# Attention opening reordered, and split products that take all high parts first

### Which function is being tuned?

```python
def reference(x, f, stage, embed):                 # x, f: (32, 512, 512) fp32
    bias = embed[stage][..., None]                 # one number for each row of a batch
    q = x + bias
    attn = jnp.einsum('bsd,btd->bst', q, f)
    attn = jax.nn.softmax(attn, axis=-1)
    return x + jnp.einsum('bst,btd->bsd', attn, f)
```

### What was edited?

The first tile's bias gets a matmul of its own (plain fp32, without splitting the embedding), the other three tiles' bias another; the matmul for the rows of all batches moves behind scores 0. Two loads of queries are issued later, and ScalarE makes one small exponential before its loads of keys 1 to 3. The instructions of every engine for the first four steps are written out in a new order. In every product, in the loop too, the four high-by-high matmuls come first, and the waits for high parts, low parts and single chunks stand each before the matmul that needs it.

```diff
-LEAD_K_HI, LEAD_K_LO = 6, 5
+LEAD_K_HI, LEAD_K_LO = 5, 4
-FIRST_Q = 2
+FIRST_Q = 1
+OPENING = 4
...
-    onehot = sb("onehot", [STAGES, B], F32R)
-    embed_hi = sb("embed_hi", [STAGES, S], F32R)
-    embed_lo = sb("embed_lo", [STAGES, S], F32R)
+    onehot = sb("onehot", [STAGES, B])
...
@ sync
+            sp.dma_start(q_sb[:, 0, 0, :, :], x_t[0, :, 0, :, :]).then_inc(first_q_loaded[0], 16)
             sp.dma_start(embed_sb[:, :], embed).then_inc(embed_loaded, 16)
-            for j in range(C):
-                sp.dma_start(q_sb[:, 0, j, :, :], x_t[0, :, j, :, :]).then_inc(first_q_loaded[j], 16)
+            sp.dma_start(q_sb[:, 0, 1, :, :], x_t[0, :, 1, :, :]).then_inc(first_q_loaded[1], 16)
+            sp.wait_ge(first_k_loaded[2], 16)
+            sp.dma_start(q_sb[:, 0, 2, :, :], x_t[0, :, 2, :, :]).then_inc(first_q_loaded[2], 16)
+            sp.dma_start(q_sb[:, 0, 3, :, :], x_t[0, :, 3, :, :]).then_inc(first_q_loaded[3], 16)
             load(sp, k_sb[:, 1, :, :], f_t, 1, 0, k_loaded[1])
             sp.wait_ge(rows_ready, 1)
             sp.dma_start(scratch, rows_sb[:, :]).then_inc(rows_stored, 16)
             sp.wait_ge(exp_done, 1)
-            sp.wait_ge(klo_done, C)
             move_probabilities(0, 0)
...
             move_probabilities(0, 1)
             load(sp, v_sb[:, 1, :, :], f_p, 1, 0, v_loaded[1])
+            sp.wait_ge(klo_done, C)
             load_batch(0, 0)
...
@ gpsimd
+            add_bias(0, 1)
             add_bias(0, 2)
             low_values(0, 0)
             add_bias(0, 3)
             for n in range(1, C):
                 low_values(0, n)
-            run_steps(pool, step)
+            add_bias(0, 4)
+            add_bias(0, 5)
+            add_bias(0, 6)
+            low_values(0, 4)
+            add_bias(0, 7)
+            run_steps(pool, step, first=OPENING)
...
@ scalar
+            act.dma_start(k_sb[:, 0, 0, :], f_t[0, :, 0, :]).then_inc(first_k_loaded[0], 16)
+            act.wait_ge(probe_ready, 1)
+            act.activation(probe[:, :], probe[:, :], ACT.Exp).then_inc(probe_ready, 1)
+            for n in range(1, C):
                 act.dma_start(k_sb[:, 0, n, :], f_t[0, :, n, :]).then_inc(first_k_loaded[n], 16)
             load(act, v_sb[:, 0, :, :], f_p, 0, 0, v_loaded[0])
             high_keys(0, 0)
+            high_keys(0, 1)
             high_queries(0, 0)
             high_keys(0, 2)
+            act.wait_ge(bias_in_psum, 1)
+            act.activation(bias[:, 0, 1:, :], ps_bias[:, 1:, :], ACT.Copy).then_inc(bias_loaded[0], 16)
+            high_keys(0, 3)
             high_queries(0, 1)
+            high_values(0, 0)
             act.wait_ge(rows_in_psum, 1)
             act.activation(rows_sb[:, :], ps_rows[:B, :], ACT.Copy).then_inc(rows_ready, 1)
+            exponentials(0, 0)
             high_queries(0, 2)
+            high_values(0, 1)
+            high_queries(0, 3)
+            exponentials(0, 1)
...
+            exponentials(0, 3)
+            high_probabilities(0, 1)
+            high_queries(0, 5)
+            high_queries(0, 6)
+            high_keys(0, 8)
+            high_values(0, 4)
+            high_values(0, 5)
+            run_steps(act, step, first=OPENING)
...
@ vector
+            maximum(0, 2)
+            transpose_probabilities(0, 0)
+            low_keys(0, 4)
+            low_probabilities(0, 0)
+            maximum(0, 3)
...
+            low_queries(0, 4)
+            transpose_probabilities(0, 1)
+            inverse(0, 0)
+            inverse(0, 1)
+            inverse(0, 2)
+            result(0, 0)
+            low_probabilities(0, 1)
+            low_queries(0, 5)
+            run_steps(dve, step, first=OPENING)
...
@ tensor, scores
-                if not very_first:
-                    wait(pe, qlo_done, m, 8, c + 1)
-                    if c % C == 0:
-                        wait(pe, klo_done, m, 8, c + C)
+                def before(kind, n):
+                    if kind == "hi hi" and n == 0:
+                        wait(pe, qhi_done, m, 8, c + 1)
+                    if kind == "lo hi" and n == 0:
+                        wait(pe, qlo_done, m, 8, c + 1)
+                    if kind == "hi hi" and c % C == 0:
+                        wait(pe, khi_done, m, 8, c + n + 1)
+                    if kind == "hi lo" and c % C == 0:
+                        wait(pe, klo_done, m, 8, c + n + 1)
+                order = HH + LH + HL
+                if opening(m, c, 0):
+                    order = HH[:3] + LH[:3] + HH[3:] + LH[3:] + HL
...
@ tensor, values
-                wait(pe, plo_done, m, 8, c + 1)
-                if c % C == 0:
-                    wait(pe, vhi_done, m, 8, 4 * (b + 1))
+                def before(kind, n):
+                    if kind == "hi hi" and n == 0:
+                        wait(pe, phi_done, m, 8, c + 1)
+                    if kind == "lo hi" and n == 0:
+                        wait(pe, plo_done, m, 8, c + 1)
+                    if kind == "hi hi" and c % C == 0:
+                        wait(pe, vhi_done, m, 8, c + n + 1)
+                    if kind == "hi lo" and c % C == 0:
+                        wait(pe, vlo_done, m, 8, c + n + 1)
+                order = HH + LH + HL if opening(m, c, 0) else HH + HL + LH
...
@ tensor, start
             pe.wait_ge(idle_ready, 1)
             idle(5)
-            pe.wait_ge(embed_lo_done, 1)
+            pe.wait_ge(embed_loaded, 16)
+            pe.wait_ge(onehot_ready, 1)
...
+            pe.matmul(ps_bias0[:, :P], columns, embed_sb[:, :P], start=True, stop=True).then_inc(bias0_in_psum, 1)
+            pe.matmul(ps_bias[:, 1:, :], columns, embed_sb[:, P:], start=True, stop=True).then_inc(bias_in_psum, 1)
+            idle(1)
+            scores(0, 0)
+            pe.matmul(ps_rows[:B, :], onehot[:, :], embed_sb[:, :], start=True, stop=True).then_inc(rows_in_psum, 1)
+            run_steps(pe, step, first=1)
```

More of the change, by code:

```diff
@@ L72, in attention @@
     wrap = sb("wrap", [STAGES, B])
-    onehot = sb("onehot", [STAGES, B], F32R)
-    embed_hi = sb("embed_hi", [STAGES, S], F32R)
-    embed_lo = sb("embed_lo", [STAGES, S], F32R)
+    onehot = sb("onehot", [STAGES, B])
     own_i = sb("own_i", [STAGES, 1], I32)
     own_f = sb("own_f", [STAGES, 1])
-    idle_sb = sb("idle_sb", [P, S])
+    idle_sb = sb("idle_sb", [P, P])
+    probe = sb("probe", [1, 1])
     ps_s = [nc.alloc_psum_tensor(f"ps_s{n}", [P, S], F32) for n in range(4)]
@@ L82, in attention @@
     ps_pT = [nc.alloc_psum_tensor(f"ps_pT{n}", [P, C, P], F32) for n in range(2)]
-    ps_bias = ps_o[0]
+    ps_bias0 = ps_o[0]
+    ps_bias = ps_pT[0]
     ps_rows = ps_o[1]
@@ L93, in attention @@
     onehot_ready = sem("onehot_ready")
+    bias0_in_psum = sem("bias0_in_psum")
     bias_in_psum = sem("bias_in_psum")
+    probe_ready = sem("probe_ready")
     rows_in_psum = sem("rows_in_psum")
@@ L104, in attention @@
     x_loaded = [sem(f"x_loaded{n}") for n in range(2)]
-    embed_hi_done = sem("embed_hi_done")
-    embed_lo_done = sem("embed_lo_done")
     first_q_ready = sem("first_q_ready")
@@ L138, in exists, with opening @@
         return 0 <= UNROLL * m + c < N if isinstance(m, int) else True
-    def is_start(m, c, last):
+    def opening(m, c, last):
         return isinstance(m, int) and UNROLL * m + c <= last
@@ L260, in add_bias @@
                 b, j = c // C, c % C
-                if is_start(m, c, C - 1):
+                if opening(m, c, C - 1):
                     pool.wait_ge(bias_loaded[0], 16)
@@ L279, in step @@
             def step(m, c):
-                if not is_start(m, c + LEAD_V_LO, C - 1):
-                    low_values(m, c + LEAD_V_LO)
+                low_values(m, c + LEAD_V_LO)
                 add_bias(m, c + LEAD_BIAS)
+            add_bias(0, 1)
             add_bias(0, 2)
@@ L296, in high_queries @@
                     return
-                if is_start(m, c, FIRST_Q - 1):
+                if opening(m, c, FIRST_Q - 1):
                     wait(act, first_q_ready, 0, 0, c + 1)
@@ L344, in step @@
                 high_probabilities(m, c - LAG_PT)
[L345 to L350, removed]
-                high_queries(m, c + LEAD_Q_HI)
-                if not is_start(m, c + LEAD_V_HI, C - 1):
-                    high_values(m, c + LEAD_V_HI)
-            for n in range(C):
+                high_keys(m, c + LEAD_K_HI)
@@ L356, in _ @@
+                high_queries(m, c + LEAD_Q_HI)
+                high_values(m, c + LEAD_V_HI)
+            act.dma_start(k_sb[:, 0, 0, :], f_t[0, :, 0, :]).then_inc(first_k_loaded[0], 16)
+            act.wait_ge(probe_ready, 1)
+            act.activation(probe[:, :], probe[:, :], ACT.Exp).then_inc(probe_ready, 1)
+            for n in range(1, C):
                 act.dma_start(k_sb[:, 0, n, :], f_t[0, :, n, :]).then_inc(first_k_loaded[n], 16)
             load(act, v_sb[:, 0, :, :], f_p, 0, 0, v_loaded[0])
-            act.wait_ge(embed_loaded, 16)
@@ L359, in _ @@
```

(74 more changed lines are left out.)

### What did one profiled run look like?

How to read it: one execution, slowest core, us unless ns; L and a number is a source line. 1 busy time by engine, 2 the same in 40 slices (tenths; PEclk the granted TensorE clock), 3 DMA queues, 4 the chain that set the end, 5 groups by cost and what they waited for, 6 DMA issues and landing times.

```text
span 721.4 us, 11591 instructions
## 1 busy us (share of the span) xinstructions
PE 708.0 (98%) x3083; PEld 582.3 (81%) x3083; DVE 545.9 (76%) x905; ACT 366.8 (51%) x772; POOL 345.4 (48%) x260
## 2 busy tenths in 40 slices
PE   8699999999999999999999999999999999999997
PEld 5588888888888888888888888888888888888885
DVE  6678777778777777777787787887877787777864
ACT  5445545546545545554545554455554455455441
POOL 3546444446454455445455445455535465544520
PEclk9899999999999999999999999999999999999999
DMA  6998999999999999999999999999999999998834
GB/s 242 337 299 258 313 305 297 310 278 307 313 305 282 329 299 290 299 300 308 309 300 296 281 318 314 298 308 293 299 297 299 294 281 327 320 295 289 281 111 152
DMA packets 116006, 209.75 MB, mean 291 GB/s; under 512 B 12914, under 2 KB 78450, under 8 KB 99864
## 3 DMA queue, kind: packets, MB, share of 16 engines
q1 hardware_dynamic: 115272, 207.49, 93.4%
q10 hardware_dynamic: 720, 2.10, 0.8%
HBM read 142.36 MB, written 33.62 MB: 244 GB/s over the span
## 4 chain that ended last, share of the span: by engine, by line
PE 95%; DMA 2%; ACT 1%; SPq 1%; DVE 1%; POOL 0%; issue 0%; DVEq 0%; POOLq 0%
PE ps_o L494 48%; PE ps_s L494 47%; DMA q_sb<-in_x_t 1%; DMA bias<-bias_rows 1%; POOL q_sb L269 0%; SPq L177 0%; ACT v_hi L324 0%; DVE pT_lo L388 0%; ACT p_sb L339 0%; ACT pT_hi L332 0%; DVE o_sb L438 0%; SPq L231 0%; DVE ps_pT L426 0%; DVE negmax L410 0%; ACT q_hi L302 0%
## 5 line engine op out<-in xcount | busy, mean ns | idle before, releaser
L276 POOL TENSOR_TENSOR v_lo<-v_sb,v_hi 128x512 fp32r<-128x512 f32 x128 | 181.4, 1418 | 265.7 <-ACT v_hi L324 262.9
L269 POOL TENSOR_TENSOR q_sb<-q_sb,bias 128x512 f32<-128x512 f32 x126 | 168.1, 1335 | 87.5 <-DMA q_sb<-in_x_t 84.0
L494 PE MATMUL ps_o<-v_hi,pT_hi 128*128 128x512 f32 x512 | 200.6, 392 | 6.3 <-DVE pT_lo L388 6.2
L339 ACT ACTIVATE p_sb<-ps_s,negmax 128x512 f32<-128x512 f32 x128 | 87.5, 684 | 225.6 <-DVE negmax L410 225.6
L494 PE MATMUL ps_s<-k_hi,q_hi 128*128 128x512 f32 x512 | 200.3, 391 | 0.0
L494 PE MATMUL ps_o<-v_lo,pT_hi 128*128 128x512 f32 x512 | 200.2, 391 | 0.0
L494 PE MATMUL ps_o<-v_hi,pT_lo 128*128 128x512 f32 x512 | 200.1, 391 | 0.0
L494 PE MATMUL ps_s<-k_lo,q_hi 128*128 128x512 f32 x512 | 200.1, 391 | 0.0
L494 PE MATMUL ps_s<-k_hi,q_lo 128*128 128x512 f32 x512 | 199.9, 390 | 0.0
L410 DVE TENSOR_REDUCE negmax<-ps_s 128x1 f32<-128x512 f32 x128 | 88.0, 687 | 114.4 <-PE ps_s L494 114.4
L314 ACT ACTIVATE k_hi<-k_sb 128x512 fp32r<-128x512 f32 x128 | 80.1, 628 | 102.6 <-PE ps_s L494 99.8
(11 more groups left out here) (34 smaller groups left out, 295.5 us busy)
## 6 DMA issues: line engine op xcount, KB each, us to landing
pb_sb<-p_sb SPq DMA_DIRECT2D x512, 64.0 KB, 5.2
x_sb<-in_x SPq DMA_DIRECT2D x32, 1024.0 KB, 8.6
out<-o_sb SPq DMA_DIRECT2D x128, 256.0 KB, 8.8
k_sb<-in_fside_t SPq DMA_DIRECT2D x31, 1024.0 KB, 9.1
q_sb<-in_x_t SPq DMA_DIRECT2D x31, 1024.0 KB, 9.1
v_sb<-in_fside SPq DMA_DIRECT2D x31, 1024.0 KB, 8.8
bias<-bias_rows SPq DMA_DIRECT2D x31, 256.0 KB, 8.5
k_sb<-in_fside_t ACTq DMA_DIRECT2D x4, 256.0 KB, 6.0
```

The lines of the kernel that those rows point to most:

```text
L269: pool.tensor_tensor(tile, tile, rows, ALU.add).then_inc(q_ready, 1)
L276: pool.tensor_tensor(v_lo[:, half, n, :], v_sb[:, half, n, :], v_hi[:, half, n, :].bitcast(F32), ALU.subtract).then_inc(vlo_done, 1)
L339: act.activation(p_sb[:, c % 4, :], ps_s[c % 4][:, :], ACT.Exp, bias=negmax[:, c % 4:c % 4 + 1], accum_out=rowsum[:, c % 4:c % 4 + 1]).the ...
L494: last = pe.matmul(bank, lhs, rhs, start=(n == 0), stop=(n == len(terms) - 1))
```

### What were the times without the change?

| | before |
|---|---|
| median of 3 runs | 723.15 us (722.54 to 723.93) |
| the profiled execution: time, span | 723.16 us, 721.4 us |
| PE (TensorE matmul) busy | 708.0 us, 98% |
| DVE (VectorE) busy | 545.9 us, 76% |
| ACT (ScalarE) busy | 366.8 us, 51% |
| POOL (GpSimd) busy | 345.4 us, 48% |
| chain that ended last, PE's share | 95% |
| mean of one DVE result (o_sb<-ps_o,rowinv,x_sb) | 729 ns |
| mean of one DVE low part of the probabilities (pT_lo) | 690 ns |

### What was predicted before the run?

TensorE was taken to bound the kernel, so gains could come only from opening and end: 723.15 - 4.4 (opening) - 1.2 (end) = 717.5 us, range 714.5 to 720.5.

### Did it help?

The kernel needs nearly the same time, 0.33% less.

The changed kernel took 721.52 us (median of 7 runs, 719.46 to 722.76) beside 723.33 us for the kernel before (median of 7, 722.54 to 723.93): ratio 0.9967, 95% interval 0.9952 to 0.9982. So it is faster, by 1.8 us in the medians, about a third of the 5.6 us that were forecast; the ratio is not that of the two medians and stands for 2.4 us (1.3 to 3.5). Three of the seven times lie at 719.5 to 719.9 us and four at 721.5 to 722.8 us, so the median depends on which group the middle run falls into.

What follows compares the result with a forecast made beforehand.

Steps and rivals of the forecast that it cites:

- TensorE bounds the loop and the change leaves it alone: Away from both ends: products follow without idle time, 2.73 us for 12 matmuls, and no matmul is taken out.
- The fear that 672 more waits might cost 0.04 us each: Products over 32 batches: if every added wait were exposed, 744 us; chance of slower by over 0.2% 0.06.
- Values 0 would start some 5 us earlier: Opening: the chain from exponential 0 to values 0 is no longer held up; start some 5 us before 28.73, full clock.
- The x load would give part of it back: Opening, VectorE: result 0 waits for x near 32.8 us, values 1 ends near 35.1 instead of 39.5; 4.4 us gained.
- The end would give 1.2 us: End: two late values products start on the high part, not waiting 0.70 us for the low; 1.2 of 1.4 counted.
- The clock was left to the range: Opening: if the wait for x makes the clock fall again, 2.5 us is given back; covered only by the range.

### Why the prediction missed

The forecast was 717.5 us (714.5 to 720.5); 721.52 was measured. The direction and the mechanism that limits the gain were named, the size was wrong by a factor of three. The term that failed is the time at which the x load would land and free the low probabilities of tile 1.

**TensorE bounds the loop and the change leaves it alone.** Right: 2.72 us for 12 matmuls before and after. The fear that 672 more waits might cost 0.04 us each did not come true: with the new order and all the new waits inside the products, and the old opening, the kernel took 721.52 us, 2.0 under the kernel before.

**Values 0 would start some 5 us earlier.** Right: 24.05 instead of 28.73 us, 4.7 earlier, and 22.8 to 24.6 in three more kernels with this opening.

**The x load would give part of it back, with x landing near 32.8 and values 1 ending near 35.1, so that 4.4 us are kept.** This term failed. The mechanism is the one that was forecast: VectorE's order puts result 0, which needs x, ahead of low probabilities 1, and TensorE waits for those. But x landed at 36.02, 3.2 us later than reckoned, and values 1 ended at 38.80, 3.7 us late (another 0.44 of it because its last four matmuls took 1.35 us and not 0.91). Before, it had ended at 39.77, so 0.97 us was left, and the slow clock of scores 5 (4.18 us instead of 2.72, granted clock 0.59 and 0.56) took that too. The 3.2 us have two halves.
- The load was issued at 24.66, not at 23.0. I took the start of the opening to be a little earlier than before; it was later. Scores 0 began at 9.60 instead of 9.08, and the bias rows' matmul, 0.97 us from start to start of the next, now stands between scores 0 and scores 1. ScalarE's exponential 0 stood behind the copy of those rows and ran at 16.45 instead of 15.15; SyncE issues the probability moves and, behind them, x only after it.
- The transfer took 11.4 us, not the 9.8 of the kernel before. Two more executions with this opening and this order of loads show 10.6 and 9.6 us, one with the old opening 9.7, and with two loads of 1 MB fewer ahead of it 6.9. One number from one trace was carried over where the same order gives 9.6 to 11.4.

These figures are of the slowest of seven executions, and a part of them belongs to it. In the profile of the kernel with low probabilities 1 ahead of result 0, whose instructions are the same up to that point, x was issued at 23.47 and landed near 34.1 us; with the new opening and the old products it was issued at 24.55 and landed at 34.14. So the landing was 1.3 to 3.2 us later than the 32.8 reckoned; where it fell in the other six executions of the changed kernel is not known.

**The main cause of the small gain** is this one wait of TensorE, 3.57 us inside values 1, for low probabilities that VectorE makes only behind a result that needs the late x load. It was shown by removing it: with low probabilities 1 and low queries 5 put ahead of result 0, and nothing else altered, the changed kernel took 718.46 us (717.95 to 719.26), 3.1 less than 721.52. With the x load issued ahead of the loads of values 1 and keys 2 instead, it took 719.16 (718.23 to 720.50). With the new opening alone and the old products the kernel took 723.47 us beside 723.5 before: with this wait in it the opening is worth nothing that can be measured (within about 1 us). The new order inside the products, with the old opening, gives 2.0 us in the medians, as much as the whole change.

**A wait that was not counted.** Scores 4 waited 1.96 us in the changed kernel. The bias row of batch 1 goes by way of rows, store, load and GpSimd, and GpSimd waited 3.1 us for that load. Values 0 had moved forward; this path had moved back, as GpSimd could start on it at 26.58 us and before at 24.88. The chain of waits does not run through it, since values 1 had to wait for x anyway.

**The whole opening, in the profiled executions.** By the chain of waits values 2 starts at 42.49 us before and at 42.98 after. The 0.49 us are made up as follows: scores 1 starts 1.55 us later (15.76, not 14.21); idle time is 5.53 instead of 6.15 us, 0.62 less; the seven products from scores 1 to scores 5 would take 19.04 us at 2.72 each, and what they took above that, at the lower clock and in the slower first steps behind a wait, is 2.65 us (42.98 - 15.76 - 5.53 - 19.04) instead of 3.09 (42.49 - 14.21 - 6.15 - 19.04), 0.44 less. 1.55 - 0.62 - 0.44 is 0.49. That execution was 1.24 us slower than the median, so by the medians this stretch kept an estimated 0.9 us (723.33 - 721.52, less the 0.89 of the end), where 4.4 were forecast.

**The end would give 1.2 us.** It gave 0.89: from the start of scores 127 to the end of the last product 14.50 us before, 13.61 after. The low part's 0.70 us had been counted as time in which TensorE stands still, twice. In the trace before, TensorE was still busy with the product ahead for most of it: the two late products started 0.24 and 0.25 us later than the next step would have come (708.97 behind a matmul at 708.50, 714.92 behind one at 714.44, at 0.23 us a step), and most of the rest is that the first step of three of the last four products takes 0.32 to 0.34 us and not 0.23. The last four products now run back to back, so TensorE itself is the limit there.

**The clock was left to the range.** I priced a fall at 2.5 us, but as the only thing that could go wrong. The late x and the fall came together: the clock fell behind the 3.57 us of wait, and the slow matmuls cost 1.9 us (4.18 instead of 2.72 for scores 5, 1.35 instead of 0.91 for the four ahead of it).

### What carries over to other kernels?

When work is put in order of need on an in-order engine, look for each instruction that waits for a load and ask what stands behind it: one result that nobody needed yet, placed ahead of a part that TensorE needed, cost 3.1 us (2.8 in the two traces). When a load lands depends on when it is issued and on what stands ahead of it in the queue; carry over neither number from an old trace without following both, and allow for a spread (here the same order of loads gave 9.6 to 11.4 us to landing, and the same instructions gave issues 1.2 us apart). Count a late operand only for the time in which the engine would stand still, and not for the whole instruction that makes it: 0.70 us of low part was 0.24 us of idle time. Issuing independent terms of a sum in the order in which their operands become ready was the cheap part of this change, and alone it gave about as much as the whole (2.0 beside 1.8 us in the medians).

### What did the runs show of the hardware that was not expected?

The same idle time led to a lower clock in one execution and not in another. Both kernels that repair the x wait have 1.96 to 1.97 us of idle time before scores 4. By the windows view, with the low part first (the granted clock is the third number from the end):

```profile
28.00:30.00 2.00, 2.00 (x8) 1.42 (x7) 1.49 (x6) 0.88 (x4) 1.83 (x2) 0.82 0.98 410
30.00:32.00 2.00, 2.00 (x6) 1.51 (x6) 1.27 (x2) 1.37 (x3) 0.00 (x0) 0.50 1.01 422
32.00:34.00 2.00, 2.00 (x9) 1.59 (x8) 0.00 (x0) 1.30 (x3) 1.15 (x1) 0.83 0.98 388
```

With the x load first:

```profile
28.00:30.00 2.00, 1.80 (x7) 1.31 (x8) 1.86 (x5) 0.88 (x4) 2.00 (x2) 1.00 1.00 418
30.00:32.00 2.00, 2.00 (x11) 1.64 (x10) 2.00 (x5) 1.53 (x3) 0.38 (x1) 1.00 1.01 426
32.00:34.00 2.00, 2.00 (x11) 1.65 (x10) 0.56 (x1) 0.00 (x0) 0.00 (x0) 1.00 0.97 396
```

In the first the clock is at its lower level (0.50, 1.2 GHz) from 30 to 32 us, 6 matmuls where the second has 11; in the second it stays at 2.4 GHz. The changed kernel itself, with the same 1.96 us, stayed at 1.00 from 28 to 34 us too. The fall comes behind the wait, when matmuls already run again. The Trainium skill, page "TensorE: Matmul & The Clock Gate", section "What's actually happening", says that the chip's look at TensorE's activity runs free of the kernel's start, so that one kernel shows different numbers of slow matmuls from run to run; these two agree with it, though the kernels are not the same and one execution of each is no proof. The fall may be a part of the spread of 3.3 us among the seven runs of the changed kernel (719.46 to 722.76, beside 1.4 for seven runs of the kernel before and 2.5 for 21); that was not tested. Another part may lie in the very first product: the 12 matmuls of scores 0 took 5.06 us in the profile of the changed kernel and 4.05 and 4.59 in those of the two repaired ones, with the same instructions up to there.

With either repair the next limit was a 64 KB move of probabilities: issued behind the batch loads, its landing released VectorE only at 37.31 and at 36.66 us. It took 10.63 and 9.40 us to land, about as long as the 1 MB load of x (10.6 us in the first of these kernels), though it is a sixteenth of its size; the median of all such moves in the kernel before is 5.2 us.
